# Readers wait for the gathers themselves instead of SyncE relays, and the conv slabs take five slots

## The edit

The relays and their semaphores go; the reading engine of each pass waits for the semaphore of the gathers, signals when the last rows are in, and waits at the end of its pass until GpSimd has reset the semaphores. A conv slab takes five slots of two groups, and SyncE stores it and waits for the store within one group's place in its program. The cut diff:

```diff
-SLAB_SLOTS = 6
+FIRST_SLOTS = 6
+CONV_SLOTS = 5
 FIRST_SLOT_UNITS = (0, 0, 2, 2, 2, 2)
-CONV_SLOT_UNITS = (0, 2, 1, 2, 1, 2)
+CONV_SLOT_UNITS = (0, 2, 2, 2, 2)
...
-        CONV_SLAB_END = {2 * SLAB_SLOTS * (k + 1) + 1: k for k in range(CONV_SLABS)}
+        CONV_SLAB_END = {2 * CONV_SLOTS * (k + 1) + 1: k for k in range(CONV_SLABS)}
...
+        def rows_in_of(eng):
+
+            def rows_in(g):
+                eng.wait_ge(gathers[g % RING], (g // RING + 1) * CH * 16 - (HALF * 16 if g == GROUPS - 1 else 0))
+
+            def last_rows_in():
+                eng.wait_ge(gathers_last, HALF * 16)
+                eng.sem_inc(rows_taken, 1)
+
+            def gathers_reset():
+                eng.wait_ge(gathers_zero, 2)
+                eng.sem_inc(gathers_zero, -2)
+            return rows_in, last_rows_in, gathers_reset
...
-                def relay(g):
-                    s = g % RING
-                    sp.wait_ge(gathers[s], (g // RING + 1) * CH * 16 - (HALF * 16 if g == GROUPS - 1 else 0))
-                    sp.sem_inc(gathered[s], 1)
...
                         for g in range(GROUPS):
-                            relay(g)
                             if g == load_at:
...
                             if g in end_at:
+                                k = end_at[g]
                                 store_slab(slab_at)
-                            if g - 1 in end_at:
-                                k = end_at[g - 1]
                                 slab_stored()
                                 if k + 1 < len(slabs):
                                     slab_at = load_slab(slabs[k + 1])
...
-                        relay_last()
...
-                        pool.wait_ge(all_relayed, 1)
-                        pool.sem_inc(all_relayed, -1)
+                        pool.wait_ge(rows_taken, 1)
+                        pool.sem_inc(rows_taken, -1)
...
-                def rows_in(g):
-                    pe.wait_ge(gathered[g % RING], 1)
-                    pe.sem_inc(gathered[g % RING], -1)
...
+                rows_in, last_rows_in, gathers_reset = rows_in_of(pe)
...
-                        act.wait_ge(gathered[g % RING], 1)
-                        act.sem_inc(gathered[g % RING], -1)
+                        rows_in(g)
...
-                            if g == 2 * CONV_SLABS * SLAB_SLOTS:
+                            if g == 2 * CONV_SLABS * CONV_SLOTS:
                                 next_units(conv_key[:, :, :], origins_of_layer(origin_f, l), origins_of_layer(origin, l))
```

More of the change, by code:

```diff
@@ L301, in build @@
         gathers_last = sem("gathers_last")
-        gathered = [sem(f"gathered{s}") for s in range(RING)]
-        gathered_last = sem("gathered_last")
-        all_relayed = sem("all_relayed")
+        rows_taken = sem("rows_taken")
         gathers_zero = sem("gathers_zero")
@@ L422, in first_units @@
             s = g - FIRST_SLOT_AT
-            if not 0 <= s < FIRST_SLABS * SLAB_SLOTS:
+            if not 0 <= s < FIRST_SLABS * FIRST_SLOTS:
                 return []
-            k, at = divmod(s, SLAB_SLOTS)
+            k, at = divmod(s, FIRST_SLOTS)
             before = sum(FIRST_SLOT_UNITS[:at])
@@ L430, in conv_units @@
             s = g // 2 - 1
-            if g % 2 or not 0 <= s < CONV_SLABS * SLAB_SLOTS:
+            if g % 2 or not 0 <= s < CONV_SLABS * CONV_SLOTS:
                 return []
-            k, at = divmod(s, SLAB_SLOTS)
+            k, at = divmod(s, CONV_SLOTS)
             before = sum(CONV_SLOT_UNITS[:at])
@@ L437, in build @@
         FIRST_SLAB_LOAD = FIRST_SLOT_AT - 1
-        FIRST_SLAB_END = {FIRST_SLOT_AT + SLAB_SLOTS * (k + 1): k for k in range(FIRST_SLABS)}
+        FIRST_SLAB_END = {FIRST_SLOT_AT + FIRST_SLOTS * (k + 1): k for k in range(FIRST_SLABS)}
         CONV_SLAB_LOAD = 0
-        CONV_SLAB_END = {2 * SLAB_SLOTS * (k + 1) + 1: k for k in range(CONV_SLABS)}
+        CONV_SLAB_END = {2 * CONV_SLOTS * (k + 1) + 1: k for k in range(CONV_SLABS)}
         assert max(*FIRST_SLAB_END, *CONV_SLAB_END) < GROUPS
@@ L745, in phase @@
                         sp.sem_inc(new_dma[MID % 2], -32)
-                        gathers_reset()
                 def adj_may_load():
@@ L980, in degrees @@
                         pe.matmul(deg_sum_ps, ones_bf[:, :], onehot[:, g % 2, j, :], start=(j == 0), stop=(j == CH - 1))
-                def rows_in(g):
-                    pe.wait_ge(gathered[g % RING], 1)
-                    pe.sem_inc(gathered[g % RING], -1)
-                def last_rows_in():
-                    pe.wait_ge(gathered_last, 1)
-                    pe.sem_inc(gathered_last, -1)
+                rows_in, last_rows_in, gathers_reset = rows_in_of(pe)
                 def row_sums(g, first, end):
@@ L1019, in first_edges @@
                             unit_sums(first_units(g))
+                        gathers_reset()
                 def gated_edges():
@@ L1363, in gate_weights @@
                     ins.then_inc(gate_full, 1)
+                rows_in, last_rows_in, gathers_reset = rows_in_of(act)
                 with act.Fori(0, n_pass):
@@ L1374, in _ @@
                             gate_weights(g, 0, HALF)
-                            act.wait_ge(gathered_last, 1)
-                            act.sem_inc(gathered_last, -1)
+                            last_rows_in()
                             gate_weights(g, HALF, CH)
@@ L1537, in stage @@
                     dve.tensor_copy(staged_src[:, s, :], src_i[:, n * CH:(n + 1) * CH]).then_inc(staged[s], 1)
[L1539 to L1545, removed]
+                rows_in, last_rows_in, gathers_reset = rows_in_of(dve)
                 def add_sums(g, degrees=False, rows_read=False):
@@ L1642, in first_edges @@
                             unit_ones_of(first_units(g + 1), keys, lane)
-                            if g == FIRST_SLOT_AT + FIRST_SLABS * SLAB_SLOTS - 1:
+                            if g == FIRST_SLOT_AT + FIRST_SLABS * FIRST_SLOTS - 1:
                                 next_units(keys, origin_f[:, 0:FIRST_SLABS], origin[:, 0:FIRST_SLABS])
```

## What the kernel has to compute

```python
h = relu(layernorm(x));  x = x + segment_sum(w[:, None] * h[src], dst) @ W0.T + b0
h = relu(layernorm(x))
c = h                                           # conv: DEPTH = 5 inner layers
for i in range(5):
    F = (ssp(rbf(w) @ fw1[i] + fb1[i]) @ fw2[i] + fb2[i]) * C(w)[:, None]
    agg = segment_sum((c @ lin1[i])[src] * F, dst) / deg
    c = layernorm(c + ssp(agg) @ lin2[i] + lb2[i]) * ln_g[i] + ln_b[i]
x = x + c
h = relu(layernorm(x))                          # gated layer
s_dst, s_src = h @ gw_dst, h @ gw_src
x = x + segment_sum(h[src] * (tanh(s_dst[dst] + s_src[src] + gb) * d[dst] * d[src] * w)[:, None], dst)
h = relu(layernorm(x));  x = x + segment_sum(h[src], dst) @ W3.T + b3
```

## Baseline

| what | value |
|---|---|
| time, median of 3 runs (lowest to highest) | 4021.72 us (4018.67 to 4029.48) |
| the profiled execution: time, span | 4021.23 us, 4019.4 us |
| GpSimd (POOL) busy | 2847.8 us, 71% of the span |
| TensorE (PE) busy | 2533.8 us, 63% |
| VectorE (DVE) busy | 2551.5 us, 63% |
| ScalarE (ACT) busy | 2160.8 us, 54% |
| gather queue: share of the 16 DMA engines | 18.5% |
| SyncE waiting for gathers at the relay (L679) | 2462.0 us |
| SyncE waiting at its table stores (L692) | 802.7 us |

### One profiled run, no edit

One profiled execution on the slowest core, in us unless ns is written; L12 is line 12 of the kernel. 1 busy time (PEld: TensorE's weight loads), 2 busy tenths in 40 slices (PEclk: granted clock), 3 DMA queues, 4 the chain that ended last, 5 costly groups with the idle time before them and its releaser, 6 DMA issues. The chain is left out here.

```text
span 4019.4 us, 57932 instructions
## 1 busy us (share of the span) xinstructions
PE 2533.8 (63%) x13126; PEld 2061.2 (51%) x13126; DVE 2551.5 (63%) x8119; ACT 2160.8 (54%) x5590; POOL 2847.8 (71%) x2925
## 2 busy tenths in 40 slices
PE   1355565777757776757776567767566675356657
PEld 1344444656646655546665456555455565334434
DVE  4145555777767777767777677777678887333333
ACT  2244444666646666646665456666466655354553
POOL 5677756777757777757777677777577775577773
PEclk8555556777767777767777677777577766567668
DMA  9946752433432444233244234342333442334443
GB/s 262 372 121 159 165 117 78 101 76 97 96 80 79 101 100 103 66 87 99 69 103 97 77 83 102 101 103 64 88 86 81 102 99 56 94 117 133 118 132 108
DMA packets 363332, 439.29 MB, mean 109 GB/s; under 512 B 79644, under 2 KB 277444, under 8 KB 359776
## 3 DMA queue, kind: packets, MB, share of 16 engines
q0 software_dynamic: 93184, 191.88, 18.5%
q1 hardware_dynamic: 235818, 185.76, 18.3%
q10 hardware_dynamic: 33974, 57.75, 5.1%
HBM read 328.91 MB, written 106.27 MB: 108 GB/s over the span
## 5 line engine op out<-in xcount | busy, mean ns | idle before, releaser
L858 POOL DMA_INDIRECT rows<-table,staged_src x2912 | 2839.5, 975 | 1118.2 <-issue 780.8
L1101 PE MATMUL pD<-scatter,msg 128*128 128x80 f32 x4160 | 749.8, 356 | 393.7 <-PEq L1099 390.8
L1101 PEld LDWEIGHTS pD<-scatter,msg 128*128 128x128 f32 x4160 | 710.3, 266 | 494.4 <-issue 491.8
L1093 PE MATMUL pC<-fw,hidden 128*128 (+1 forms) x4160 | 778.5, 359 | 240.7 <-PEq L1091 239.8
L1241 ACT ACTIVATE scatter<-onehot,c_e 128x80 f32<-128x80 bf16 x2080 | 549.9, 346 | 625.7 <-ACTq L1239 625.5
L1093 PEld LDWEIGHTS pC<-fw,hidden 128*128 128x128 f32 x4160 | 725.5, 268 | 279.4 <-issue 279.2
L1530 DVE TENSOR_SCALAR onehot<-lanes,dst_rel 128x80 bf16<-128x80 f32 x2912 | 555.4, 283 | 31.7 <-DVEq L1401 31.6
L992 PE MATMUL pD<-scatter,rows 128*128 128x80 f32 x1664 | 330.3, 381 | 271.1 <-PEq L976 216.5
L992 PEld LDWEIGHTS pD<-scatter,rows 128*128 128x128 f32 x1664 | 316.0, 291 | 293.1 <-issue 293.0
L1739 DVE TENSOR_TENSOR msg<-msg,rows 128x512 f32<-128x512 f32 x520 | 337.3, 689 | 104.4 <-DVEq L1541 97.9
L1275 ACT ACTIVATE hidden<-hidden 128x512 f32<-128x512 f32 x520 | 327.5, 630 | 63.6 <-ACTq L1166 3.6
(11 more groups left out here) (275 smaller groups left out, 2638.0 us busy)
## 6 DMA issues: line engine op xcount, KB each, us to landing
rows<-table,staged_src POOLq DMA_INDIRECT x2912
score<-adj SPq DMA_DIRECT2D x26, 1637.5 KB
adj<-score SPq DMA_DIRECT2D x26, 1637.5 KB
adj<-x SPq DMA_DIRECT2D x5, 8400.0 KB, 65.5
basis<-basis_d ACTq DMA_DIRECT2D x130, 256.0 KB, 2.8
deg<-adj SPq DMA_DIRECT2D x8, 1536.0 KB, 6.7
hidden<-adj SPq DMA_DIRECT2D x9, 1024.0 KB
basis<-adj SPq DMA_DIRECT2D x17, 512.0 KB, 6.3
```

Source lines behind the costliest of these rows:

```text
L858: pool.indirect_dma_start(out=rows[:, s, j, 0:width], out_offset=None, in_=tab[:, :], in_offset=bass.IndirectOffsetOnAxis(ap=staged_src[:, ...
L1093: mm = pe.matmul(filt_ps[h][:, c * D:(c + 1) * D], hidden[:, strip(g, h), c * P:(c + 1) * P], fw2[:, l, :], start=True, stop=True)
L1101: mm = pe.matmul(sum_ps, msg_of(g, h)[:, c * D:(c + 1) * D], scatter[:, g % 2, HALF * h + c, :], start=(h == 0 and c == 0), stop=(h == 1 a ...
```

## Forecast, written ahead of the run

The prediction took GpSimd's 2,912 gathers to bound the kernel, about 1.25 us each, some 520 us a pass, the rest waiting. Savings of 33 + 15 + 4 = 52 us gave 3970 us, range 3946 to 3997 us.

## On the chip

The edit saved 1.1% of the run time.

The kernel after takes 3979.09 us (median of 3 runs, 3974.35 to 3980.94), the kernel before 4021.72 us: 42.6 us less, a ratio of 0.989 with a 95% interval from 0.9869 to 0.991. The forecast was 3970 us within 3946 to 3997 us. The profiled execution after spans 3972.4 us, 47.0 us less than the 4019.4 us before.

The account below looks back on a forecast made before the run.

Parts of the forecast that it names:

- main term: Start of the first pass: without relays TensorE starts near 97 us instead of 145.35 us; 33 us of the gain.
- Held readers at the start: Start of the first pass: readers freed of SyncE's late first relay come up to 48 us earlier; 33 us taken.
- the gathers still share the DMA engines with the fills: Start of the first pass: the reason given for taking only 33 us of the 48 us.
- The ends of the conv passes: Ends of four conv passes: shorter waits around the fourth slab's store and before the next pass; about 15 us.
- with five slots that store comes eight groups earlier: Conv pass ends: the fourth slab's store moves to where VectorE can catch up; the step behind about 15 us.
- The fifth conv pass: End of the fifth conv pass: moving unit work away from it may give some 4 us more.
- the forecast's own counter-argument: Five passes of 40 groups: two units in nearly every slot cost VectorE about 0.5 us a group, ending at some 4100 us.

## Looking back

### Why the prediction was right in its main term and wrong in three steps

The main cause of the 42.6 us is the order of SyncE's program at the start of the first pass. Before, SyncE issued five fills from 58.88 to 145.08 us and could pass on the first landed group only then; TensorE waited 48.71 us for rows that had long landed. When the kernel after was given back that one wait, for one group, its first pass took 584.0 us, against 583.1 us before and 547.8 us after (546.9 us on the chip of the 584.0 us). Of the 47.0 us between the two profiled executions 35.2 us lie there.

**Held readers at the start.** The forecast took 33 us of a wait of 48 us, and 35.2 us came. GpSimd issued its last gather of the pass 12.7 us earlier, as forecast (some 12 us), and the gap behind it fell from 48.8 to 26.0 us. The size was right, its reason was not: I took off 15 us because "the gathers still share the DMA engines with the fills". TensorE summed groups 0 to 9 from 95.50 to about 162 us without any wait for rows, while the fills were on their way (73.7 us from issue to landing, by the median). The Trainium skill's page "DMA: Bandwidth & Descriptors", section on queues, rings and completion order, says that each DMA engine takes turns, packet by packet, between the queues that have work for it. By that rule the gathers' queue gets its turn beside a full queue of fills, and the trace agrees: between 100 and 150 us the gathers' queue moved 1291 packets beside 3477 of SyncE's, and TensorE first waited for rows at 394 us. Beside the store of a slab no such turns are seen: from 548 to 554 us SyncE's queue moved 2254 packets and the gathers' queue 2, and there the measurement decides.

What took back the rest stands at the other end of the pass. VectorE staged group 0 at 149 us before and 99 us after, group 49 at 592 and 547 us, group 50 at 598 and 563 us: 50 us of lead became 45 and then 35 us. GpSimd had issued its last gather by 558.08 us, so that the readers ran into the pace of the gathers, and the store of the pass's last slab, issued at 546.53 us, delayed group 50 by 9.10 us. With that store left out, the wait was gone and the pass 8.5 us shorter than after. The wait is shown by that, its price in time is not: four traces of one and the same first pass with the store took 544.2 to 554.8 us, the store met group 50 in two of them, group 51 in one and no group in the longest, and without the store the kernel as a whole was no faster than another with it on the same chip (3974.90 and 3972.95 us). That some 13 us of the wait went by the end of the pass, where 15 us had been taken off for its start, is luck.

**The ends of the conv passes.** The forecast gave 15 us to four such ends, and these four passes are 17.1 us shorter in the two traces. The step that failed is what it was put down to, "with five slots that store comes eight groups earlier". The relays were what cost the time. On one chip the four passes took 2236.0 us with relays and six slots (in a kernel that differs from the one before in the first pass alone), 2218.9 us without relays and still with six slots, and 2216.0 and 2221.4 us without relays and with five; on another, without relays, five slots took 2227.7 us and six 2227.8 us. By the traces the relay held the store: in the first conv pass it went out 11.2 us after VectorE's last addition before, and 0.4 us after it with six slots and no relays. That this shift alone makes the gap is argued from the order of the rows; no kernel moved the store by itself. Nor is the size firm: the gaps were 17.0 to 17.8 us with five and 17.8 to 18.3 us with six slots, but on another chip 18.0 to 20.3 us and 19.1 to 22.6 us, where those of the kernel before were not traced.

**The fifth conv pass.** The forecast gave it some 4 us less, since unit work moved away from its end; it took 5.0 us more. Side by side, five slots made this pass 3.3 us longer than six on one chip and 4.1 and 5.1 us on another (there in two kernels that differ from the one after in the first pass alone). Here VectorE has more to do in a group and stays behind the gathers: it staged group 40 at 464.6 us into the pass after and at 449.5 us before, group 51 at 580.6 and 575.2 us. The denser units cost it 15 us by the end of the slabs, and the eleven groups without units gave back all but 5 us. It is the forecast's own counter-argument (two units in nearly every slot make VectorE slower than GpSimd, by 0.5 us a group and 100 us in all, a price that no row stood for), true in one pass of five and for 5 us instead of 100 us; in the other four VectorE caught up.

So the three misses (15 us taken off for the wrong reason, the conv ends put down to the slots, and the fifth pass at +5 instead of -4) touched little of a sum that rested on one wait; the time of 3979.09 us lies 9 us above the forecast. Two figures beside the sum do not come out: 0.975 us a gather and 0.30 us between two make 1.28 us and not 1.25 us (the gathers of the trace follow each other by 1.25 us, most of them with 0.94 us and 0.30 us, and the 521 us from first to last gather of the first pass after bear the pace out), and those 100 us on top of 4022 us make 4122 us, not "some 4100 us".

### What to carry to other kernels

An engine that only passes signals on is as late as the slowest instruction ahead of it in its own program: look for large DMA issues between relays first, and count the issue time of each, not the transfer's. Reordering such a program moves the hold to the next relay unless everything slow is moved, as fills placed between relays did (11 us gained instead of some 30); letting the reader wait for the DMA itself takes the order out of the question. When a lead is won at the start of a pass that another engine paces, ask at which group the readers run into that pace, and what else is in flight there.

### What the runs showed of the hardware that was not expected

A small store can block its issuer as long as a large one. With the fills between relays, a 128 KB store of the table behind five fills of 8400 KB took 26.02 us to issue, where the median issue of such stores is 0.36 us; in the kernel after, the same store took 29.34 us there.

The gathers, issued by GpSimd on a queue of their own, kept landing in time beside these fills, while the DMA engines moved 403 GB/s in all in the second fortieth of the span; a slab store of 1637.5 KB at 546.53 us delayed one group by 9.10 us. Two things in the trace make the smaller transfer hurt more. The early groups had been issued up to 50 us before TensorE took them, and group 50 only just before. And the store left the gathers almost no packets: between 548 and 554 us its queue moved 2254 packets of about 0.5 KB and the gathers' queue 2, though GpSimd kept issuing gathers; between 100 and 150 us, beside the fills, SyncE's queue moved 3477 packets of about 4.4 KB and the gathers' queue 1291 (a gather makes 32, and 40 were issued in that time). Behind the fifth slab's store of the kernel before, at 530.01 us, it was the same (2139 and 23 packets from 531.5 to 537.5 us). Whether the size of the packets is the reason no run shows.
